# A graph layer's last, partial period: the order of block 33, the start of block 34, and a finer first part of the output pass

## The chip, the cores and the metric

The kernel runs on one core of a Trainium2 chip. The metric is the device time of one execution in microseconds. The engines named here are TensorE (PE in the profile, with its weight loads as PEld), VectorE (DVE), ScalarE (ACT), GpSimd (POOL) and the queue of SyncE (SP), which issues plain transfers.

## The reference

A layer norm with a ReLU gives 6250 node rows of 256 features. For 106,250 edges sorted by destination, the layer sums over the edges of each node a linear map of both ends' rows, in three weightings. Four 256-wide parts are then mapped by W2, scaled, batch-normalised over all nodes, and added to the input:

```python
h = jnp.maximum(_layernorm(x, axis=-1), 0.0)
z2 = jnp.concatenate([h[src], h[dst]], axis=1)
e = z2 @ W1 + b1
mean_agg = seg(e) / jnp.maximum(deg, 1.0)[:, None]
s = seg(jnp.abs(w)) + EPS
wn = w / s[dst]
dir_av = seg(e * jnp.abs(wn)[:, None])
dir_dx = jnp.abs(seg(e * wn[:, None]) - h)
out = (jnp.concatenate([h, mean_agg, dir_av, dir_dx], axis=1) @ W2 + b2) * snorm_n
out = relu((out - mu) / jnp.sqrt(var + BN_EPS) * gamma + beta)   # mu, var over the nodes
return x + (h + out)
```

## The kernel before

The sum over edges comes first and the product with W1 after it, so a block of nodes needs only three weighted sums of `h[src]` (`acc`, one set for each of two alternating blocks), the sums of the weights, and its own rows.

The edges are cut into 208 groups of 512. GpSimd gathers a group's rows with four indirect transfers into a ring of three (line 456). TensorE multiplies them with a selection matrix (`sum_group`, line 533), ScalarE copies the result to `grp` (line 713), TensorE turns it (`turn_group`, lines 544 and 545), and VectorE adds it into `acc` (`add`, line 923), which waits for the turn.

Six groups make a period. In period k the groups of block k are summed while block k - 1 is finished in six parts, one behind each group (`edge_loop`, line 265). There are 34 whole periods (0 to 33, 182 nodes a block) and a last one of four groups, for block 34 of 153 nodes. Before the change, parts 0 to 3 of block 33 stand behind the four last groups, parts 4 and 5 behind them, and then the six parts of block 34. Each engine runs its own written-out program in this order, with semaphores between them.

The parts on TensorE (`product`): 0 turns the block's own rows (line 578), 1 is their product with the lower half of W1 ("b product", line 551), 2 the products of the first two sums ("a products", line 551), 3 the third a product and the first quarter of the output product (`add_out`, line 558), 4 and 5 two more quarters, and 6 (`GROUPS`) the last quarter, which is called ahead of part 0 of the next block. On VectorE (`part`): 1 finishes the block before (`finish`, lines 950 and 954) and takes the reciprocals of this block (lines 971 to 973); 2, 3 and 4 correct one of the three sums each (`value`, lines 935, 938 and 939), part 4 with a subtraction (line 982). On ScalarE: 0 copies the turned rows (line 722), 1 copies the overlap of `acc` and adds b1 (lines 728 and 731), 5 takes the absolute value (line 736) that part 6 of TensorE waits for.

After block 34 VectorE gathers the batch statistics (line 1063 and on). Then the last pass goes over 49 chunks of 128 nodes in steps of four: ScalarE normalises (line 750, two instructions a step), TensorE turns (line 635), VectorE adds to `xh` (line 1078) and SP stores (line 381). The last chunk has 106 rows.

## Time and profile before

| | |
|---|---|
| three timed runs | 1155.47, 1155.98, 1159.93 us; median 1155.98 |
| the profiled execution | 1154.97 us, of which the span is 1153.1 us |
| busy: PE, DVE, ACT, POOL | 807.0, 653.6, 263.5, 805.6 us |
| mean granted TensorE clock | 0.918 of full speed |
| last gather issued, from the span's start | 1095.37 us |
| last pass begins (first normalisation) | 1125.01 us |

Times in rows count from the start of the span. The stretch that the diff touches runs from about 1083 us, where the last period begins, to the end of the span. Between the profiled execution's own time and its span lie 1.9 us.

### The profile page before, as it was taken

The page shows a single profiled execution, that of the slowest core. Times are in us where ns is not written, and L with a number is a line of the kernel's source. Part 1 is how long each engine was busy: PE and PEld are TensorE (multiplying, and loading weights), DVE is VectorE, ACT ScalarE, POOL GpSimd, SP SyncE. Part 2 cuts the span into 40 slices and gives each one's busy share as a digit, 9 for nine tenths or more (in the row PEclk, how much of TensorE's full clock was granted, in tenths as well). Part 3 has the DMA queues.
Part 4 walks back from the last instruction along what each step waited for, and adds up shares of the span by engine and source line. Part 5 has one row for each costly group of instructions (what it writes and reads, how often), then busy time and mean ns, then how long its engine had stood idle before and what let it go on. Part 6 is the DMA issues. An engine that isn't in the chain of part 4 may idle for free.

```text
span 1153.1 us, 17987 instructions
## 1 busy us (share of the span) xinstructions
PE 807.0 (70%) x4997; PEld 629.8 (55%) x4997; DVE 653.6 (57%) x1749; ACT 263.5 (23%) x530; POOL 805.6 (70%) x853
## 2 busy tenths in 40 slices
PE   2047787777666777778768777876777777777674
PEld 1025565566555555656556555655555556655464
DVE  6758755555555555555554555555555555555565
ACT  5744112111111111111111111111111111111106
POOL 5751777777777777777777777777777777777700
PEclk9998889888999988998998999899988988899997
DMA  9953445544445444444454555545554454544406
GB/s 290 357 179 91 131 145 144 143 141 144 142 143 143 143 140 134 134 134 142 143 140 137 143 143 142 141 143 143 142 140 143 143 143 144 142 138 129 131 10 223
DMA packets 117123, 170.81 MB, mean 148 GB/s; under 512 B 16779, under 2 KB 90477, under 8 KB 117101
## 3 DMA queue, kind: packets, MB, share of 16 engines
q0 software_dynamic: 39936, 109.11, 32.5%
q1 hardware_dynamic: 75227, 60.58, 18.0%
q10 hardware_dynamic: 1938, 0.85, 0.3%
q8 instruction: 10, 0.16, 0.1%
q14 instruction: 12, 0.10, 0.0%
HBM read 156.84 MB, written 13.64 MB: 148 GB/s over the span
## 4 chain that ended last, share of the span: by engine, by line
POOL 41%; issue 28%; PE 10%; DMA 9%; DVE 6%; ACT 3%; SPq 1%; DVEq 1%; POOLq 0%; ACTq 0%
POOL ring L456 41%; DMA ring<-h_rows,idx 8%; PE bank L533 4%; PE bank L551 2%; PE bank L558 1%; ACT y_t L750 1%; ACT y_t L665 1%; DMA h_rows<-y_t 1%; PE bank L544 1%; DVE stats L994 1%; DVE acc L923 1%; DMA xh<-in_x 1%; PE bank L545 0%; DVE stats L807 0%; DVE xh L988 0%
## 5 line engine op out<-in xcount | busy, mean ns | idle before, releaser
L456 POOL DMA_INDIRECT ring<-h_rows,idx x792 | 761.5, 962 | 269.4 <-issue 232.7
L533 PE MATMUL bank<-ring,sel 128*64 128x257 f32 x1608 | 238.9, 420 | 278.3 <-DMA ring<-h_rows,idx 246.8
L923 DVE TENSOR_TENSOR acc<-acc,bank 128x189 f32 x416 | 145.8, 351 | 309.2 <-PE bank L545 199.2
L533 PEld LDWEIGHTS bank<-ring,sel 128*64 128x64 f32 x1608 | 112.2, 143 | 353.7 <-issue 209.3
L713 ACT ACTIVATE grp<-bank 128x257 f32<-128x257 f32 x208 | 80.3, 386 | 783.3 <-PE bank L545 772.2
L558 PE MATMUL bank<-acc,w 128*128 128x182 f32 (+2 forms) x840 | 162.5, 342 | 1.4 <-ACT acc L736 1.4
L551 PE MATMUL bank<-acc,w 128*128 128x182 f32 (+2 forms) x840 | 156.4, 342 | 0.0
L551 PEld LDWEIGHTS bank<-acc,w 128*128 128x128 f32 x840 | 146.8, 215 | 0.0
L558 PEld LDWEIGHTS bank<-acc,w 128*128 128x128 f32 x840 | 144.8, 212 | 1.9 <-ACT acc L736 1.9
L544 PE MATMUL bank<-ident,grp 128*128 128x128 f32 x416 | 100.7, 328 | 17.0 <-DVE acc L923 16.8
L938 DVE TENSOR_TENSOR spread_b<-spread_b,bank 128x364 f32<-128x364 f32 (+2 forms) x105 | 55.3, 526 | 96.0 <-PE bank L551 88.4
L544 PEld LDWEIGHTS bank<-ident,grp 128*128 128x128 f32 x416 | 44.9, 151 | 109.6 <-issue 96.2
L545 PE MATMUL bank<-ident,grp 128*128 128x128 f32 x416 | 92.1, 308 | 0.0
L911 DVE TENSOR_TENSOR sel<-sel,edges_f 128x168 f32<-128x168 f32 x208 | 69.7, 335 | 27.3 <-DVE sel L908 2.5
L973 DVE RECIPROCAL inv<-inv 128x364 f32<-128x364 f32 (+2 forms) x35 | 83.5, 2385 | 1.2
L545 PEld LDWEIGHTS bank<-ident,grp 128*128 128x128 f32 x416 | 73.5, 221 | 0.0
L728 ACT ACTIVATE acc<-acc 128x1926 f32<-128x1926 f32 x34 | 61.3, 1802 | 0.1
L939 DVE TENSOR_TENSOR acc<-spread_b,inv 128x364 f32<-128x364 f32 (+2 forms) x105 | 56.2, 535 | 3.6
L551 PE MATMUL bank<-h_blk,w 128*128 128x182 f32 (+2 forms) x280 | 56.9, 353 | 0.5 <-ACT h_blk L722 0.5
L908 DVE TENSOR_TENSOR sel<-nodes_iota,edges_f 128x84 f32<-128x84 f32 x208 | 51.2, 246 | 10.4 <-PE bank L533 9.0
L935 DVE TENSOR_TENSOR spread_b<-b_rows,acc 128x364 f32<-128x364 f32 (+2 forms) x105 | 55.2, 526 | 0.2
L551 PEld LDWEIGHTS bank<-h_blk,w 128*128 128x128 f32 x280 | 50.6, 220 | 0.7 <-ACT h_blk L722 0.7
(98 smaller groups left out, 542.9 us busy)
## 6 DMA issues: line engine op xcount, KB each, us to landing
acc<-first_sums SPq DMA_DIRECT2D x34, 819.0 KB, 5.7
ring<-h_rows,idx POOLq DMA_INDIRECT x792
xh<-in_x SPq DMA_DIRECT2D x12, 512.0 KB, 9.8
h_rows<-y_t SPq DMA_DIRECT2D x12, 512.0 KB
out<-xh SPq DMA_DIRECT2D x12, 512.0 KB
h_rows_sb<-h_rows SPq DMA_DIRECT2D x33, 182.0 KB
sn<-in_node_vec SPq DMA_DIRECT2D x33, 91.0 KB, 3.4
w<-in_L_gnn_W SPq DMA_DIRECT2D x1, 1024.0 KB, 6.6
```

What stands on the lines that cost most here:

```text
L456: pool.indirect_dma_start(out=ring[:, q % RING * TILES + t, 0:D], out_offset=None, in_=h_dram, in_offset=bass.IndirectOffsetOnAxis(ap=idx[ ...
L533: last = pe.matmul(group_ps[q % 2][u * COLS:(u + 1) * COLS, :], sel[:, q % 2, t, :], early(g * TILES + t) if was_early else ring[:, q % RI ...
L544: pe.transpose(to[:, h * P:(h + 1) * P], grp[:, h * P:(h + 1) * P], ident[:, :])
L545: pe.matmul(to[:, HALVES * P:PARTS * P], grp[:, D:D + 1].to_broadcast([P, P]), ident[:, :], start=True, stop=True, skip_group_check=True). ...
L551: last = pe.matmul(to[:, ho, 0:w], weights[:, c * HALVES + h, ho * P:(ho + 1) * P], of[:, h, :], start=(start and h == 0), stop=(stop and ...
L558: last = pe.matmul(out_ps[:, ho, 0:w], w2[:, c * HALVES + h, ho * P:(ho + 1) * P], of[:, h, :], start=(c == 0 and h == 0 and ho == 0), sto ...
L713: act.activation(grp[:, :], group_ps[q % 2], ACT.Copy).then_inc(grp_kept, 1)
L728: act.activation(acc[:, 1 - b, :, 0:AHEAD], acc[:, b, :, NB:W], ACT.Copy).then_inc(acc_shifted, 1)
L911: dve.tensor_tensor(s[:, :, 1:SUMS, :], s[:, :, 0:1, :].to_broadcast([P, TILES, 2, WINDOW]), edges_f[:, ABS_W:W_ + 1, at].rearrange("p v t ...
L923: dve.tensor_tensor(to, to, turned[:, :, u, 0:SEL].rearrange("p h (v n) -> p v h n", v=SUMS), ALU.add).then_inc(added, 1)
L939: return dve.tensor_tensor(to, spread_b[:, :, 0:w], inverse_of.unsqueeze(1).to_broadcast([P, HALVES, w]), ALU.mult)
L973: dve.reciprocal(inv[:, :, 0:w], inv[:, :, 0:w]).then_inc(rows_ready, 1)
```

## The change

Three things change, all behind the main loop.

1. In the last period the parts of block 33 stand in other slots, a different table for each engine: `last_slots` says which parts follow each of the four groups. On TensorE it is (0, 1), (2), (3, 4), (5); on VectorE (0), (1), (2, 3), and part 4 stands inside the last group's code, ahead of the last two additions; on ScalarE the order of instructions stays what it was.
2. Part 0 of block 34 on TensorE, the turn of its rows, goes ahead of the last quarter of block 33's output product. VectorE's part 1 of block 34 takes the reciprocals first and finishes block 33 behind them; a semaphore of its own replaces one of the nine counted steps.
3. The last pass goes in pieces of 1, 1, 2 and then 4 chunks, so 15 pieces in place of 13.

```diff
+        pieces = [(0, 1), (1, 1), (2, 2)] + [(c, SUPER) for c in range(SUPER, full, SUPER)] + [(full, 1)]
...
-        def edge_loop(engine, group, part):
+        def edge_loop(engine, group, part, last_slots=((0, 1), (), (), (2, 3, 4, 5))):
 
             def period(k, b, n):
                 for q in range(n):
                     group(k, b, q)
-                    if not known(k, 0):
+                    if known(k, periods):
+                        for p in last_slots[q]:
+                            part(p, k - 1, 1 - b)
+                    elif not known(k, 0):
                         part(q, k - 1, 1 - b)
...
-            for p in range(rest, GROUPS):
-                part(p, periods - 1, 1)
             for p in range(GROUPS):
                 part(p, periods, 0)
...
             def product_and_last(p, j, b):
+                if known(p, 0) and known(j, periods):
+                    product(0, j, b)
+                    product(GROUPS, j - 1, 1 - b)
+                    return
...
-            edge_loop(pe, group, product_and_last)
+            edge_loop(pe, group, product_and_last, ((0, 1), (2,), (3, 4), (5,)))
...
-            edge_loop(act, group, part)
+            edge_loop(act, group, part, ((0,), (1,), (), (5,)))
...
-                    if not known(j, 0):
+                    if not known(j, 0, periods):
                         finish(j - 1, 1 - b)
...
-                    step(j, 1, dve.tensor_single_scalar(inv_abs, weight_abs, SUM_EPS, ALU.add))
+                    set_inv = dve.tensor_single_scalar(inv_abs, weight_abs, SUM_EPS, ALU.add)
+                    if known(j, periods):
+                        set_inv.then_inc(last_inv, 1)
+                        dve.wait_ge(last_inv, 1)
+                    else:
+                        step(j, 1, set_inv)
                     dve.reciprocal(inv[:, :, 0:w], inv[:, :, 0:w]).then_inc(rows_ready, 1)
+                    if known(j, periods):
+                        finish(j - 1, 1 - b)
...
                 if known(k, periods) and q == rest - 1:
+                    part(4, periods - 1, 1)
                     for m in (q - 1, q):
                         add(k * GROUPS + m, m, b)
...
-            edge_loop(dve, group, part)
+            edge_loop(dve, group, part, ((0,), (1,), (2, 3), ()))
...
-            for s in range(supers + 1):
-                n, rows = super_of(s)
-                m = slice(s * SUPER * P, s * SUPER * P + (n - 1) * P + rows)
+            for c, n in pieces:
+                m = slice(c * P, (c + n - 1) * P + piece_rows(c, n))
                 for h in range(HALVES):
                     last = act.activation(y_t[:, h, m], y_t[:, h, m], ACT.Relu, bias=bn_shift[:, h:h + 1],
                                           scale=bn_scale[:, h:h + 1])
```

The loops of TensorE, VectorE and SP over the last pass change in the same way.

VectorE in the kernel before, from the last two groups' additions on (line 923; the rows named ISA are the same additions' preparation) to the reciprocals of block 34. Rows with width 182 are those of block 33, with 153 those of block 34:

```order
L923 ISA [waits grp_turned,added]
L923 TENSOR_TENSOR acc<-acc,bank 128x9x21
L923 ISA [waits added]
L923 TENSOR_TENSOR acc<-acc,bank 128x9x21
L935 TENSOR_TENSOR spread_b<-b_rows,acc 128x364 [waits val_ready]
L938 TENSOR_TENSOR spread_b<-spread_b,bank 128x364 [waits a_done,blk_steps]
L939 TENSOR_TENSOR acc<-spread_b,inv 128x2x182 [waits blk_steps]
L935 TENSOR_TENSOR spread_b<-b_rows,acc 128x364 [waits val_ready]
L938 TENSOR_TENSOR spread_b<-spread_b,bank 128x364 [waits a_done,blk_steps]
L939 TENSOR_TENSOR acc<-spread_b,inv 128x2x182 [waits blk_steps]
L982 TENSOR_TENSOR acc<-acc,h_blk 128x2x182 [waits blk_steps]
```

VectorE in the changed kernel, from the last addition on (line 936, formerly 923), through the reciprocals (lines 984 to 991, formerly 971 to 973) and the finish of block 33 (lines 963 and 967, formerly 950 and 954), to the first correction of block 34:

```order
L936 ISA [waits added]
L936 TENSOR_TENSOR acc<-acc,bank 128x9x21
L984 TENSOR_SCALAR inv<-acc 128x153 [waits diff_ready,added]
L985 TENSOR_SCALAR inv<-acc 128x153
L991 RECIPROCAL inv<-inv 128x2x153 [waits last_inv]
L963 SCALAR_TENSOR_TENSOR y_t<-bank,small,sn 128x182 [waits out_done,sn_loaded1]
L963 SCALAR_TENSOR_TENSOR y_t<-bank,small,sn 128x182
L967 BN_STATS bn<-y_t 128x6 [waits blk_steps]
L967 BN_STATS bn<-y_t 128x6
L948 TENSOR_TENSOR spread_b<-b_rows,acc 128x2x153 [waits b_ready,rows_ready]
L951 TENSOR_TENSOR spread_b<-spread_b,bank 128x2x153 [waits a_done,blk_steps]
L952 TENSOR_TENSOR acc<-spread_b,inv 128x2x153 [waits blk_steps]
```

The seven corrections of block 33 that stood behind the last addition stand ahead of the last two groups' additions now, and the reciprocals stand ahead of the finish.

TensorE in the kernel before, from the turn of the last group (lines 544 and 545) on; line 551 is an a product, line 558 a quarter of the output product:

```order
L544 MATMUL bank<-ident,grp 128x128 [waits added,grp_kept]
L544 MATMUL bank<-ident,grp 128x128
L545 MATMUL bank<-ident,grp 128x128
L551 MATMUL bank<-acc,w 128x182 [waits b_ready]
L551 MATMUL bank<-acc,w 128x182 x3
L558 MATMUL bank<-h_blk,w 128x182 [waits blk_done]
L558 MATMUL bank<-h_blk,w 128x182 x3
L558 MATMUL bank<-acc,w 128x182 [waits val_ready]
L558 MATMUL bank<-acc,w 128x182 x3
L558 MATMUL bank<-acc,w 128x182 [waits val_ready]
L558 MATMUL bank<-acc,w 128x182 x3
L558 MATMUL bank<-acc,w 128x182 [waits abs_ready]
```

TensorE in the changed kernel, from the same place; line 588 (formerly 578) is the turn of block 34's rows, line 568 a quarter of the output product, line 561 with `h_blk` the b product of block 34:

```order
L554 MATMUL bank<-ident,grp 128x128 [waits added,grp_kept]
L554 MATMUL bank<-ident,grp 128x128
L555 MATMUL bank<-ident,grp 128x128
L568 MATMUL bank<-acc,w 128x182 [waits val_ready]
L568 MATMUL bank<-acc,w 128x182 x3
L588 MATMUL bank<-ident,h_rows_sb 128x91 [waits rows_loaded,diff_ready]
L588 MATMUL bank<-ident,h_rows_sb 128x62
L588 MATMUL bank<-ident,h_rows_sb 128x91
L588 MATMUL bank<-ident,h_rows_sb 128x62
L568 MATMUL bank<-acc,w 128x182 [waits abs_ready]
L568 MATMUL bank<-acc,w 128x182 x3
L561 MATMUL bank<-h_blk,w 128x153 [waits h_copied]
```

Of the five dense steps of block 33 that stood behind the last turn, two are left there; the turn of block 34's rows stands between them.

## Rows read from the trace of the kernel before

**Rows 1.** Page, part 4: the whole chain that ended last, by line.

```profile
POOL ring L456 41%; DMA ring<-h_rows,idx 8%; PE bank L533 4%; PE bank L551 2%; PE bank L558 1%; ACT y_t L750 1%; ACT y_t L665 1%; DMA h_rows<-y_t 1%; PE bank L544 1%; DVE stats L994 1%; DVE acc L923 1%; DMA xh<-in_x 1%; PE bank L545 0%; DVE stats L807 0%; DVE xh L988 0%
```

**Rows 2.** Chain of waits, 1099 to 1126: start us, us, what.

```profile
1102.75 0.36 DVE acc L923
...
1103.51 0.54 DVE spread_b L935
...
1107.50 0.52 ACT acc L736
...
1109.69 0.73 DVE y_t L950 x2
...
1111.37 2.08 DVE inv L973
1113.47 0.49 DVE spread_b L935
...
1118.59 0.47 ACT acc L736
```

**Rows 3.** Timeline, last groups: start, us, engine, line, work, [idle before <-releaser].

```profile
1094.85 2.63 PE L551 MATMUL bank<-acc,w 128*128 128x182 f32 x16
...
1096.35 0.53 DVE L938 TENSOR_TENSOR spread_b<-spread_b,bank 128x364 f32<-128x364 f32 x1 [2.13 <-PE bank L551]
...
1099.49 1.09 PE L533 MATMUL bank<-ring,sel 128*64 128x257 f32 x8 [2.01 <-DMA ring<-h_rows,idx]
...
1101.40 0.83 DVE L923 TENSOR_TENSOR acc<-acc,bank 128x189 f32 x2 [2.87 <-PE bank L545]
```

**Rows 4.** Timeline behind the last addition: TensorE and the copy that adds b1.

```profile
1108.06 1.50 PE L558 MATMUL bank<-acc,w 128*128 128x182 f32 x8 [0.59 <-ACT acc L736]
...
1109.39 0.88 PE L578 MATMUL bank<-ident,h_rows_sb 91*128 91x91 f32 x4
...
1110.79 1.31 PE L551 MATMUL bank<-h_blk,w 128*128 128x153 f32 x8 [0.52 <-ACT h_blk L722]
...
1112.13 0.67 ACT L731 ACTIVATE b_rows<-bank,small 128x153 f32<-128x153 f32 x2 [1.40 <-PE bank L551]
...
1116.09 2.24 PE L558 MATMUL bank<-acc,w 128*128 128x153 f32 x16
```

**Rows 5.** Windows: stretch, its length, busy (count) by engine, PEclk, DMA share, GB/s.

```profile
1095.00:1100.00 5.00, 2.99 (x23) 2.65 (x23) 1.78 (x4) 0.39 (x1) 1.01 (x2) 1.00 0.38 57
...
1125.00:1130.00 5.00, 3.42 (x16) 3.43 (x17) 1.28 (x2) 5.00 (x8) 0.00 (x0) 0.50 0.01 3
1060.00:1062.00 2.00, 2.00 (x9) 2.00 (x8) 0.01 (x1) 1.66 (x2) 1.70 (x2) 0.53 0.46 138
1130.00:1131.00 1.00, 1.00 (x11) 1.00 (x10) 0.71 (x2) 1.00 (x3) 0.00 (x0) 0.93 0.06 19
1131.00:1132.00 1.00, 1.00 (x10) 0.77 (x8) 1.00 (x2) 1.00 (x2) 0.00 (x0) 1.00 1.01 349
...
1149.00:1150.00 1.00, 0.00 (x0) 0.00 (x0) 0.00 (x0) 0.00 (x0) 0.00 (x0) 0.50 0.71 192
```

**Rows 6.** Timeline of the last pass.

```profile
1125.01 17.78 ACT L750 ACTIVATE y_t<-y_t,small 128x512 f32<-128x512 f32 x26 [0.82 <-DVE small L1069]
...
1126.58 5.43 PE L635 MATMUL bank<-ident,y_t 128*128 128x128 f32 x32 [6.17 <-ACT y_t L750]
1128.65 1.28 DVE L1078 TENSOR_TENSOR xh<-xh,bank 128x512 f32<-128x512 f32 x2 [3.68 <-PE bank L635]
1129.96 16.35 SPq L381 DMA_DIRECT2D out<-xh  x13
...
1133.63 1.09 PE L635 MATMUL bank<-ident,y_t 128*128 128x128 f32 x8 [0.32 <-ACT y_t L750]
```

**Rows 7.** Lines 750 and 1078: count, ns min/median/max, first and last start, forms.

```profile
L750 ACT ACTIVATE y_t<-y_t,small x26: 462/799/812, 1125.0 to 1142.3; 128x512 f32<-128x512 f32 x24, 128x106 f32<-128x106 f32 x2
...
L1078 DVE TENSOR_TENSOR xh<-xh,bank x25: 414/682/690, 1128.7 to 1144.4; 128x512 f32<-128x512 f32 x24, 106x256 f32<-106x256 f32 x1
```

More of the change, by code:

```diff
@@ L230, in build @@
         blk_steps = sem("blk_steps")
+        last_inv = sem("last_inv")
         val_ready = sem("val_ready")
@@ L263, in block_of @@
             return j * NB - margin, 0, NB
-        def edge_loop(engine, group, part):
+        assert rest == 4
+        def edge_loop(engine, group, part, last_slots=((0, 1), (), (), (2, 3, 4, 5))):
             def period(k, b, n):
@@ L376, in _ @@
             edge_loop(sp, group, lambda p, j, b: None)
-            for s in range(supers + 1):
-                n, rows = super_of(s)
-                sp.wait_ge(fin_ready, s + 1)
-                sp.dma_start(super_rows(out, s), xh[0:rows, super_chunks(s), :]).then_inc(out_stored, 16)
-            sp.wait_ge(out_stored, 16 * (supers + 1))
+            for i, (c, n) in enumerate(pieces):
+                rows = piece_rows(c, n)
+                sp.wait_ge(fin_ready, i + 1)
+                sp.dma_start(out[c * P:c * P + (n - 1) * P + rows, :].rearrange("(c p) n -> p c n", c=n),
+                             xh[0:rows, c:c + n, :]).then_inc(out_stored, 16)
+            sp.wait_ge(out_stored, 16 * len(pieces))
         @block.gpsimd
@@ L745, in _ @@
             act.wait_ge(bn_ready, 1)
-            for s in range(supers + 1):
-                n, rows = super_of(s)
-                m = slice(s * SUPER * P, s * SUPER * P + (n - 1) * P + rows)
+            for c, n in pieces:
+                m = slice(c * P, (c + n - 1) * P + piece_rows(c, n))
                 for h in range(HALVES):
@@ L1071, in _ @@
             dve.wait_ge(xh_steps, supers + 1)
-            for s in range(supers + 1):
-                n, rows = super_of(s)
-                dve.wait_ge(y_turned, s + 1)
+            for i, (first, n) in enumerate(pieces):
+                rows = piece_rows(first, n)
+                dve.wait_ge(y_turned, i + 1)
                 for c in range(0, n, 2):
                     m = min(2, n)
-                    to = xh[0:rows, s * SUPER + c:s * SUPER + c + m, :]
-                    last = dve.tensor_tensor(to, to, bank[2 * (s % 4) + c // 2][0:rows, 0:m * D].rearrange(
+                    to = xh[0:rows, first + c:first + c + m, :]
+                    last = dve.tensor_tensor(to, to, bank[2 * (i % 4) + c // 2][0:rows, 0:m * D].rearrange(
                         "p (c n) -> p c n", c=m), ALU.add)
```

18 lines of the change are left out of this document (10 added, 8 removed).

## The prediction

> **What bounds the kernel now.** I read the page's chain first: by line, 41% of the span is the issue of gathers on POOL [rows 1]. The diff leaves that loop alone, so only the end can move. Next the chain of waits in order of time, from the last gather on; the reader is to see there that nearly every step is VectorE's. The last additions begin at 1102.75 and the seven corrections of block 33 follow at 1103.51; the absolute value is at 1107.50, the finish of block 33 at 1109.69, the reciprocals at 1111.37, the first correction of block 34 at 1113.47 and its absolute value at 1118.59 [rows 2]. Then the timeline ahead of it, for what the engines do while they wait for gathers: TensorE stood idle 2.01 us before the last group and VectorE 2.87 us before the next-to-last addition [rows 3]. So work of block 33 stands behind the last gather though its inputs were there before it. Last the windows of the output pass: from 1131 on the DMA share is 1.01 at 349 GB/s, and it falls to 0.71 only at 1149 [rows 5]. That pass is bound by the transfers once they run.
>
> **Part 1 and 2: block 33 and the start of block 34.** Before, 1113.47 - 1103.51 = 9.96 us lie between the end of the additions and the first correction of block 34 [rows 2]. They are the corrections (1107.50 - 1103.51 = 3.99 with the handover), the absolute value, TensorE's last quarter and its handovers (1109.69 - 1107.50 = 2.19), the finish and the two small instructions ahead of the reciprocal (1111.37 - 1109.69 = 1.68), and the reciprocal (2.10).
>
> After: behind the last addition come the reciprocals and the finish alone, the same instructions in the other order, 1.68 + 2.10 = 3.78 us. The first reciprocal instruction now waits for the addition's own end, which overlapped by some 0.1 us before. So the first correction stands at 1103.51 + 0.1 + 3.78 = 1107.4, which is 6.1 us sooner, if three covers hold.
>
> Cover one, VectorE ahead of the last additions. The moved work is the second correction triple, and the third with the subtraction, 3.99 us. There is the 2.87 us idle time before the next-to-last addition, and the 2.13 us wait of the first block 33 correction for TensorE, which goes because the a products stand one group earlier [rows 3]. That is 5.0 for 3.99, so 1.0 us to spare. If it did not fit, the excess would stand on the path one for one, at most 3.99.
>
> Cover two, TensorE ahead of the last group. It gets three dense steps (third a product, two quarters) behind the next-to-last group where it had two a products, 2.63 us for both or 1.31 each [rows 3]. They would end about 1094.85 + 3.94 = 1098.8; the last group's rows land at 1099.49, so 0.7 us remains. The b product goes ahead of the first of these groups and waits 0.5 us for ScalarE's copy; it may delay that group by 0.1 to 0.2 us, which the next gather's wait hides. The gathers wait only for TensorE's sums three groups back, so POOL has nothing new to wait for. SP's two loads for block 34 keep their place and their conditions.
>
> Cover three, TensorE behind the last turn. It has one quarter of block 33 (1.3), the turn of the rows (0.5 to 0.88), the last quarter (1.3 to 1.5) and the b product (1.31), then ScalarE's copy (0.67) [rows 4]. The b product began at 1110.79 and the copy at 1112.13, 1.34 later. I put the moved a product's old start of 1102.4, right behind the turn of the last group in the timeline, under the quarter: 1102.4 + 1.2 + 0.5 + 1.2 = 1105.3 for the b product (weight loads overlap, so a step costs about 1.2 back to back), + 1.34 + 0.67 = 1107.3 for the end of the copy. VectorE wants it at 1107.4. This is a tie, and the dear ends of the prices (0.88 and 1.5) would cost 0.6 us. TensorE's seven dense steps of block 34 took 1110.79 to 1118.33 (1116.09 + 2.24), 7.54 us [rows 4]; from 1105.3 they end at 1112.85, and the absolute value, 6.1 sooner than 1118.59 and 0.5 long, at 1113.0. It just fits. The last quarter of block 33 waits for an absolute value that ScalarE can do right behind its copy of the last group, so it is early, and the reciprocals' wait for the subtraction of block 33 has long been met.
>
> So this part brings 6.1 at most; I take 6.0, with 5.2 as the low end while the clock holds. It was 1.00 in 1095 to 1100 [rows 5], and TensorE has more to do there than before.
>
> **Part 3: the last pass in pieces.** Count from the first normalisation, 1125.01. Before, one step is two instructions of 512 columns, 0.706 apart ((17.78 - 0.46 - 0.37) / 24) and 0.80 long; VectorE begins at 3.64 and SP issues the first store at 4.95 [rows 6]. Data runs from 1131 on, that is some 1.0 after the issue [rows 5]. One step's store is 524 KB, at 340 GB/s 1.54 us, so the second step's data begins near 7.5, and the rest follows without a break.
>
> After: an instruction of 128 columns is shorter by (799 - 462) / 406 = 0.83 ns a column [rows 7], so they start 0.39 apart, and those of 256 columns 0.49. The first piece is normalised at 0.87, the third begins at 1.54, the first piece of four at 2.52, and that is done at 4.02; the second step before was done at 2.92. The small pieces cost ScalarE 1.1 us. TensorE's clock was 0.50 in 1125 to 1130 and 0.93 in 1130 to 1131 [rows 5]; eight turns took 2.07 at the lower level (1126.58 to VectorE's 1128.65) and 1.09 at the upper [rows 6]. The first store then goes out at about 2.1 (two turns 0.7, one addition of 0.41 [rows 7]), 2.9 us sooner. But four chunks last the transfers 1.54 us in all, and the piece of four behind them is turned from 4.1 on: at the upper clock it is ready for SP at 4.1 + 1.1 + 1.3 = 6.5, at the lower at 4.1 + 2.1 + 1.3 = 7.5. The transfers have run dry by then, so its data starts 1.0 later, at 7.5 to 8.5, against 7.5 before. From there on the same 45 chunks are bound by the transfers. So the early store is given back, and this part costs 0 to 1.0 us; I take 0.5, since the clock rose near 1130, and as far behind the first turn that would be in the middle of this piece.
>
> Here the Trainium skill, page "TensorE: Matmul & The Clock Gate", section "HAM oscillation — how this bites in real kernels", speaks against the change: TensorE that gets its work in short bursts with waits between runs at the half clock. By it all four first pieces run at the lower clock, and the cost is the upper end, 1.0 us. The trace agrees as far as the 0.50 behind the idle time at the start of the pass goes [rows 5]; no row shows such small bursts.
>
> **The sum.** 6.0 - 0.5 = 5.5 us, range 4.2 to 6.1. Against the profiled execution, 1154.97 (its span 1153.1 and 1.9 around it), that is 1149.5. The median shown is 1.0 us above that execution; on its footing it is 1150.5. I forecast 1150.0, between the two.
>
> **Rivals.**
> - TensorE becomes the bound. For it: the tie in cover three. Against it: its steps there run back to back in the trace. With the dear prices and one more handover of 0.3, 0.9 us goes: 6.0 - 0.9 - 0.5 = 4.6, 1150.9.
> - The early first store carries to the end. For it: the transfers are the bound, and they start 2.9 sooner. Against it: ScalarE and TensorE don't deliver the next piece sooner. 6.0 + 2.9 = 8.9, 1146.6.
> - Block 33 doesn't get out ahead of the last additions, so the change doesn't do what it says: the third triple slips past them. For it: 1.0 us of room. Against it: both releasers are early by 1 us. 6.0 - 3.99 = 2.0, with part 3 1.5: 1154.0.
> - The stores' fixed cost adds up. 13 stores ran in a row at share 1.01 [rows 5], which says that it doesn't; if each of the first three small ones held the queues for the 1.0 seen at the first issue beside its own data, they would still be through at 7.7, so by rows nothing is lost. By the Trainium skill, page "DMA: Bandwidth & Descriptors", section "Anatomy of one DMA — SWDGE (gpsimd) path", a transfer has a fixed 2 us beside its bytes, which it gives for another issuing engine; taken in series, three small stores would hold the transfers to about 9.3, an estimate by that page, and the time would be some 1151.5.
> - Slower: the granted clock falls to its lower level (1.2 in place of 2.4 GHz) behind the last turn. It fell so amid busy work, to 0.53 in 1060 to 1062 [rows 5]. All of TensorE's steps from 1102.4 to the end of block 34 would double: 2.9 + 7.5 + 1.3 = 11.7 more, less 0.4 of slack: 11.3 - 5.5 = 5.8 slower, 1161. It decides from where half of that stretch runs so. Against it: 1.00 in 1095 to 1100 with less work than now.
>
> **Chances.** Forecast 0.68, TensorE the bound 0.12, early store carries 0.08, doesn't get out ahead 0.05, fixed cost 0.04, slower 0.03. About 0.5%, 5.8 us, is what a measurement of this kernel can tell from no change, so the line is 1150.2. The forecast's own range is 1149.0 to 1151.2, and a little over half of it lies below the line: 0.37, and with the early store 0.45 faster. The rest of the forecast and three rivals are within: 0.52. Slower 0.03. The range is 1147.9 to 1152.2, which takes in both footings, TensorE as the bound and part of the early store.
>
> **What would show it.** Right: in the changed trace the reciprocals follow the last addition at once, the first correction of block 34 follows the finish of block 33 without a wait for ScalarE's copy, and the first normalisation comes 5.5 to 6.1 us sooner; the first store goes out some 2 us behind it, then the transfers pause before the first piece of four, and the span ends 28 to 29 us behind the first normalisation, where it was 28.1. Wrong: a wait of VectorE for that copy or for an a product of over 0.5 us; an idle time of VectorE ahead of the last additions that is gone; transfers without a pause from the first store on; a clock under 1.00 in the 15 us behind the last gather.

## The result, and the profile after

The changed kernel takes 1152.87 us, the median of nine runs (1151.12 to 1155.63). The kernel before takes 1156.7 over its nine runs. The ratio is 0.9967, with a 95% interval from 0.9956 to 0.9978: 3.8 us faster, 2.5 to 5.1 by the interval. Forecast were 1150.0 and a range up to 1152.2, so the time lies just outside the range, on the forecast's side of no change. The profiled execution took 1152.44 us, its span 1150.3.

All comparisons of traces below cut the end of the span in the same places: the issue of the last gather, the start of the last addition instruction of the last two groups ("the additions"), the first correction of block 34, and the first normalisation of the last pass. The stretch from the last gather to the first normalisation is called the stage, the rest to the end of the span the pass. The timeline of GpSimd gives the first cut, of the kernel before and then of the changed one:

```profile
1095.37 0.94 POOL L456 DMA_INDIRECT ring<-h_rows,idx  x1 [0.30 <-issue]
```

```profile
1096.53 1.03 POOL L466 DMA_INDIRECT ring<-h_rows,idx  x1 [0.30 <-issue]
```

The chain of waits of the changed kernel, 1090 to 1125 (start us, us, what), gives the rest, and answers to [rows 2]:

```profile
1093.35 1.81 ACT acc L742
...
1095.37 0.36 DVE acc L936
...
1103.19 0.35 DVE acc L936
...
1104.31 1.24 PE bank L568 x8
1105.55 0.71 PE bank L588 x4
1106.26 1.43 PE bank L568 x8
1107.69 1.05 PE bank L561 x8
1108.76 0.68 ACT b_rows L745 x2
...
1109.53 0.49 DVE spread_b L948
...
1114.65 0.47 ACT acc L750
...
1121.06 4.04 ACT y_t L763 x8
```

The seven corrections of block 33 are gone from behind the last addition, and block 34's first correction (line 948) comes at 1109.53, where it was at 1113.47. Between the last two groups' additions (the pair at 1103.19 is the next-to-last) and that correction the chain now runs through TensorE and ScalarE, not through VectorE. The stage takes 1121.06 - 1096.53 = 24.53 us, and took 1125.01 - 1095.37 = 29.64: 5.1 shorter. The pass takes 1150.3 - 1121.06 = 29.24, and took 1153.1 - 1125.01 = 28.09: 1.15 longer. Together that is 4.0 us. The span shrank by 2.8 only, because the last gather was issued 1.16 later. Over all traces here that issue lies between 1094.6 and 1099.7, also among kernels in which it has the same program ahead of it, so it is not counted as the change's own. The timed 3.8 agrees with the 4.0.

The windows of the changed kernel show what went otherwise than forecast (columns as in [rows 5]): the stretch ahead of the last groups, one behind them, the start of the pass and its end.

```profile
1085.00:1088.00 3.00, 3.00 (x14) 2.24 (x11) 0.32 (x1) 0.39 (x1) 2.12 (x3) 0.50 0.31 89
...
1108.00:1112.00 4.00, 4.00 (x33) 4.00 (x32) 3.44 (x9) 0.67 (x2) 0.00 (x0) 1.00 0.00 0
...
1126.00:1129.00 3.00, 3.00 (x16) 3.00 (x15) 1.42 (x3) 3.00 (x5) 0.00 (x0) 0.50 0.26 87
1129.00:1130.00 1.00, 1.00 (x10) 1.00 (x9) 1.00 (x2) 1.00 (x3) 0.00 (x0) 0.86 0.61 206
1130.00:1131.00 1.00, 1.00 (x10) 0.82 (x9) 1.00 (x3) 1.00 (x3) 0.00 (x0) 1.00 0.97 319
1131.00:1146.00 15.00, 7.67 (x58) 6.01 (x57) 10.60 (x18) 8.95 (x14) 0.00 (x0) 0.90 1.02 337
1146.00:1147.00 1.00, 0.00 (x0) 0.00 (x0) 0.00 (x0) 0.00 (x0) 0.00 (x0) 0.50 0.71 196
1147.00:1148.00 1.00, 0.00 (x0) 0.00 (x0) 0.00 (x0) 0.00 (x0) 0.00 (x0) 0.50 0.14 40
1148.00:1149.00 1.00, 0.00 (x0) 0.00 (x0) 0.00 (x0) 0.00 (x0) 0.00 (x0) 0.50 0.12 41
```

In 1085 to 1088 the granted clock was 0.50, the lower of its two levels. In the pass it was 0.50 until 1129, and the transfers came to full rate near 1130, nine us behind the first normalisation, with four chunks gone ahead of that; before it was six us, with none gone [rows 5]. The last four rows show that the transfers end at two very different rates, which the experiments take up.

### The profile page after: what moved, and what is told of

Read it like the earlier page. It is cut to its first block, busy times and chain, and to the rows that moved or that the text cites. A ratio compares the mean times of both kernels' runs of the same rounds, so it can differ in the third digit from the quotient of the medians.

```text
span 1150.3 us, 17997 instructions
## 1 busy us (share of the span) xinstructions
PE 813.7 (71%) x4997; PEld 633.0 (55%) x4997; DVE 653.4 (57%) x1750; ACT 265.0 (23%) x534; POOL 807.2 (70%) x853
## 4 chain that ended last, share of the span: by engine, by line
POOL 42%; issue 29%; PE 10%; DVE 6%; DMA 6%; ACT 4%; DVEq 1%; SPq 1%; POOLq 0%; ACTq 0%
POOL ring L466 42%; DMA ring<-h_rows,idx 5%; PE bank L543 4%; PE bank L561 2%; PE bank L568 2%; ACT y_t L763 2%; ACT y_t L679 1%; DMA h_rows<-y_t 1%; DVE acc L936 1%; PE bank L554 1%; DVEq L1044 1%; DVE stats L1014 1%; DVE spread_b L951 1%; ACT acc L742 1%; PE bank L555 1%
## 5 line engine op out<-in xcount | busy, mean ns | idle before, releaser
L543 PE MATMUL bank<-ring,sel 128*64 128x257 f32 x1608 | 241.4, 423 | 268.9 <-DMA ring<-h_rows,idx 217.9
L561 PE MATMUL bank<-h_blk,w 128*128 128x182 f32 (+2 forms) x280 | 60.2, 368 | 0.6 <-ACT h_blk L736 0.6
L561 PEld LDWEIGHTS bank<-h_blk,w 128*128 128x128 f32 x280 | 54.0, 232 | 0.7 <-ACT h_blk L736 0.7
```

The lines of the kernel that those rows point to most:

```text
L543: last = pe.matmul(group_ps[q % 2][u * COLS:(u + 1) * COLS, :], sel[:, q % 2, t, :], early(g * TILES + t) if was_early else ring[:, q % RI ...
L561: last = pe.matmul(to[:, ho, 0:w], weights[:, c * HALVES + h, ho * P:(ho + 1) * P], of[:, h, :], start=(start and h == 0), stop=(stop and ...
```

## The experiments

Two questions were put to the chip. Where is the 1 us that the stage lacks of its 6.0: is it the clock's fall ahead of the last groups, or is TensorE behind the last turn the new bound in every execution? And what do the pieces cost, and through what: ScalarE's own lost time, the lower clock at their start, or the stores? Each edit is against the changed kernel unless it says otherwise. The table gives what the traces show, in us, between the cuts; the clock in it is the lowest of the 3 us that lie some 8 to 11 ahead of the last gather's issue. Each row is one trace. The timed intervals of most single edits overlap that of the changed kernel, so what an edit is worth is read from the traces.

| run | clock there | stage | of it, last gather to the additions | additions to the first correction of 34 | pass |
|---|---|---|---|---|---|
| before | 1.00 | 29.6 | 7.8 | 10.3 | 28.1 |
| changed | 0.50 | 24.5 | 8.5 | 4.5 | 29.2 |
| steps of four | 1.00 | 23.6 | 7.6 | 4.5 | 28.1 |
| pieces alone | 1.00 | 29.3 | 7.5 | 10.2 | 28.9 |
| clock up | 0.50 | 24.6 | 8.6 | 4.5 | 29.4 |
| last store split | 1.00 | 23.6 | 7.6 | 4.5 | 27.1 |
| clock up, shorter | 1.00 | 23.6 | 7.6 | 4.5 | 28.1 |
| clock held | 1.00 | 23.9 | 7.9 | 4.5 | 29.8 |
| four and split | 0.50 | 24.5 | 8.5 | 4.5 | 26.1 |
| slots alone | 1.00 | 24.8 | 7.6 | 5.7 | 29.0 |
| start of 34 alone | 1.00 | 27.9 | 7.9 | 8.5 | 28.9 |
| four, split, clock up | 1.00 | 23.9 | 7.8 | 4.6 | 25.6 |
| pieces, split, clock up | 1.00 | 23.7 | 7.7 | 4.5 | 26.7 |
| four, split, clock both | 1.00 | 23.6 | 7.5 | 4.6 | 25.1 |

### Steps of four: the first two parts without the pieces

```diff
-        pieces = [(0, 1), (1, 1), (2, 2)] + [(c, SUPER) for c in range(SUPER, full, SUPER)] + [(full, 1)]
+        pieces = [(c, SUPER) for c in range(0, full, SUPER)] + [(full, 1)]
```

> The new order of block 33 and 34 with the old last pass (13 steps). Theory A (the pieces themselves cost about 1.1 us, as the span behind the first normalisation grew from 28.1 to 29.2 us): 28.1 +- 0.4 us from the first normalisation to the end of the span, and a time 1.1 us under the changed kernel's, some 0.9957 of the kernel before. Theory B (the pieces are neutral and the 1.1 us are the level of one execution): 28.7 to 29.5 us there, and 0.9967 as the changed kernel. From the issue of the last gather to the first normalisation both expect 23.6 to 24.6 us (24.5 changed, 29.6 before).

Measured: 1150.12 us, ratio 0.9954 (0.9936 to 0.9973). The pass is back at 28.1, as in the kernel before, so the pieces cost 1.1. The stage is 23.6, 6.0 shorter than before. What differs from the changed kernel is the clock ahead of the last groups (windows, then the timeline behind them):

```profile
1084.00:1088.00 4.00, 3.44 (x26) 3.04 (x26) 2.80 (x11) 0.86 (x2) 3.09 (x4) 1.00 0.44 135
```

```profile
1098.73 1.09 PE L543 MATMUL bank<-ring,sel 128*64 128x257 f32 x8 [0.67 <-DMA ring<-h_rows,idx]
...
1100.63 0.83 DVE L936 TENSOR_TENSOR acc<-acc,bank 128x189 f32 x2 [0.76 <-PE bank L555]
...
1106.99 0.48 DVE L948 TENSOR_TENSOR spread_b<-b_rows,acc 128x306 f32<-128x306 f32 x1 [0.38 <-ACT b_rows L745]
```

TensorE waited 0.67 us for the last group's rows and VectorE 0.76 for the turn: the covers that the prediction counted (0.7 and 1.0) are there.

Not all of the 6.0 belongs to the change. TensorE starts on the last group's rows 1098.73 - 1094.92 = 3.8 us behind the issue of the last gather, and in the kernel before 1099.49 - 1095.37 = 4.1 behind it [rows 3]. It waits for the rows in both, so they landed 0.3 sooner here. That changes from trace to trace with either order of block 33: the first line is from "pieces alone", which has the old slots (last gather issued at 1095.95, 3.8), the second from "four, split, clock up", which has the new ones (1094.79, 4.1).

```profile
1099.75 1.09 PE L539 MATMUL bank<-ring,sel 128*64 128x257 f32 x8 [0.23 <-DMA ring<-h_rows,idx]
```

```profile
1098.90 1.09 PE L546 MATMUL bank<-ring,sel 128*64 128x257 f32 x8 [0.85 <-DMA ring<-h_rows,idx]
```

With rows that land as late as before, the stage is the 23.9 of that second trace, and the gain 5.7. With rows that land at 3.8 in both, it is 29.3 ("pieces alone") against 23.6, again 5.7. The stretch from the additions to the first correction lost as much (10.3 to 4.5). So 5.7 is the change's own.

In the changed kernel's timeline the covers are not there:

```profile
1086.86 2.12 PE L568 MATMUL bank<-acc,w 128*128 128x182 f32 x8
...
1095.37 0.84 DVE L936 TENSOR_TENSOR acc<-acc,bank 128x189 f32 x2 [2.12 <-ACT acc L742]
...
1100.70 1.09 PE L543 MATMUL bank<-ring,sel 128*64 128x257 f32 x8
1103.19 0.83 DVE L936 TENSOR_TENSOR acc<-acc,bank 128x189 f32 x2
...
1109.53 0.48 DVE L948 TENSOR_TENSOR spread_b<-b_rows,acc 128x306 f32<-128x306 f32 x1 [0.38 <-ACT b_rows L745]
```

A quarter of the output product took 2.12 us at the lower clock, and 1.40 in "steps of four". TensorE's next steps came later for it, and behind them ScalarE's copy of the overlap of `acc` (line 742, at 1093.35 in the chain above). VectorE's addition waited 2.12 for that copy, until 1095.37, 1.16 ahead of the last gather's issue; in "steps of four" the same addition stands 2.94 ahead of it. So it came 1.8 later, and from there VectorE waits for no engine up to the pair of additions at 1103.19. With the room of 0.76 taken off, 1.0 us is left, and that pair comes 0.95 later than in "steps of four" (6.66 for 5.71 behind the last gather's issue). Both traces show the same wait of 0.38 for ScalarE's copy of the b product.

### Pieces alone: the third part on the kernel before

The list `pieces` and the four engines' loops over it, put into the kernel before; nothing else of the change.

```diff
+        pieces = [(0, 1), (1, 1), (2, 2)] + [(c, SUPER) for c in range(SUPER, full, SUPER)] + [(full, 1)]
...
-            for s in range(supers + 1):
+            for c, n in pieces:
```

> The kernel before with the last pass in pieces of 1, 1, 2, 4 and nothing else. Theory A: 29.0 to 29.4 us from the first normalisation to the end of the span, a time of 1.001 of the kernel before. Theory B: 28.1 us there and 1.000. A third theory, that the first store's 2.9 us carry to the end: 25.5 us and 0.9975.

Measured: 1158.08 us, ratio 1.0012 (1.0 to 1.0024). The pass takes 28.9, 0.8 more than with steps of four, and the stage is that of the kernel before (29.3). The pieces don't help without the first two parts either. Two windows:

```profile
1132.00:1133.00 1.00, 1.00 (x11) 0.82 (x8) 1.00 (x3) 1.00 (x3) 0.00 (x0) 1.00 0.00 0
...
1134.00:1135.00 1.00, 0.68 (x7) 0.45 (x5) 1.00 (x3) 1.00 (x3) 0.00 (x0) 1.00 1.04 339
```

The transfers had run dry by 1132, though stores had gone out before, and were at full rate in 1134.

### Clock up: TensorE kept busy ahead of the pass

Twenty matmuls into a bank that nobody reads, behind the last quarter of block 34's output product, so that the clock is up at the first turn of the pass. The shorter form, further down, has eleven.

```diff
             product(GROUPS, periods, 0)
 
+            for _ in range(20):
+                pe.matmul(bank[0][:, 0:D], ident[:, :], w1[:, 0, :], start=True, stop=True, skip_group_check=True)
```

> The changed kernel with 20 more matmuls of 256 columns on TensorE, whose result nothing reads, between block 34 and the last pass, so that the granted clock is still at its upper level at the first turn. Theory A1 (half of the pieces' cost is the lower clock while the first four pieces are turned): the first piece of four goes to its store at 6.5 us behind the first normalisation in place of 7.4, and the pass takes 28.2 to 28.4 us. Theory A2 (ScalarE's 1.1 us alone set it): the pass stays at 29.2. If the matmuls are still running at the first turn the pass is longer by the overlap.

Measured: 1152.75 us, ratio 0.9971 (0.9961 to 0.9981), and the pass 29.4. This run tells nothing of the clock's price, because the matmuls themselves took too long (timeline, TensorE; the profile counts each of the twenty as two):

```profile
1115.74 8.80 PE L642 MATMUL bank<-w,ident 128*128 128x256 f32 x40
```

They end at 1124.54, and the first normalisation was at 1120.51, so the first turn of the pass came 3.9 us behind it. The stage, though, is a second case of the clock's fall: 0.50 ahead of the last groups, and 24.6.

### Clock up, shorter: eleven matmuls

```diff
-            for _ in range(20):
+            for _ in range(11):
```

> As the run with 20 more matmuls ahead of the last pass, with 11: there each took 0.44 us, and they ended 3 us behind the time at which the first turn could begin, so that run told nothing. Theory A1 (the lower clock in the first turns is half of what the pieces cost): the first piece of four goes to its store at 6.4 us behind the first normalisation in place of 7.4, and the pass takes 28.1 to 28.4 us in place of 29.2. Theory A2 (ScalarE's added 1.1 us alone): 29.0 to 29.3.

Measured: 1151.81 us, ratio 0.9963 (0.9949 to 0.9977), stage 23.6 and pass 28.1. The matmuls end at 1121.97, and the clock stays up through the pieces (windows; the first normalisation is at 1121.82):

```profile
1122.00:1126.00 4.00, 1.62 (x9) 0.91 (x10) 1.53 (x3) 4.00 (x9) 0.00 (x0) 1.00 0.19 66
1126.00:1128.00 2.00, 1.68 (x14) 1.45 (x15) 0.96 (x2) 2.00 (x4) 0.00 (x0) 1.00 0.39 131
1128.00:1129.00 1.00, 0.68 (x6) 0.45 (x5) 0.88 (x2) 1.00 (x2) 0.00 (x0) 1.00 0.00 0
1129.00:1130.00 1.00, 0.83 (x8) 0.59 (x6) 0.88 (x3) 1.00 (x3) 0.00 (x0) 1.00 0.73 246
```

Against the changed kernel's 29.2 the pass gains 1.1 from the clock. But the transfers still run dry in 1128 to 1129. With TensorE at full clock and ScalarE busy all the time, ScalarE delivers the first piece of four too late: TensorE waits 0.76 us for it at the first turn of that piece. So the pieces' cost and the clock's are two separate ones.

### Last store split

The last store has 106 rows. Here it goes out as one of 96 and one of 10 rows.

```diff
-                sp.dma_start(out[c * P:c * P + (n - 1) * P + rows, :].rearrange("(c p) n -> p c n", c=n),
-                             xh[0:rows, c:c + n, :]).then_inc(out_stored, 16)
...
+                cut = rows // 16 * 16
+                sp.dma_start(out[c * P:c * P + (n - 1) * P + cut, :].rearrange("(c p) n -> p c n", c=n),
+                             xh[0:cut, c:c + n, :]).then_inc(out_stored, 16)
+                if cut < rows:
+                    sp.dma_start(out[c * P + cut:c * P + rows, :], xh[cut:rows, c, :]).then_inc(out_stored, 16)
```

> The changed kernel with the last store of 106 rows cut in two, 96 and 10 rows. In both traces the DMA share is 0.13 for the last 3 us, two of sixteen engines. If those two carry the last store alone and everybody waits for them, the end of the span comes 2.0 to 2.6 us sooner (0.998 of the changed kernel). If these 3 us are the completion of the stores before and not the last store's data, nothing changes (within 0.4 us).

Measured: 1150.0 us, ratio 0.9945 (0.9932 to 0.9958). The pass takes 27.1, 2.1 less than in the changed kernel. Windows at the end:

```profile
1148.00:1149.00 1.00, 0.00 (x0) 0.00 (x0) 0.00 (x0) 0.00 (x0) 0.00 (x0) 0.50 1.01 294
1149.00:1150.00 1.00, 0.00 (x0) 0.00 (x0) 0.00 (x0) 0.00 (x0) 0.00 (x0) 0.50 0.32 97
```

In the changed kernel the share stood at 0.14 and 0.12 for the last store, at 40 GB/s, which is two of sixteen engines. Here it falls from 1.01 to 0.32 in the next us, and the span ends at 1150.4. The Trainium skill, page "DMA: Bandwidth & Descriptors", section "Why a DMA increments its semaphore by 16 and not by 1", says that a transfer is spread over the largest number of engines up to 16 that divides the slowest dimension of both its sides. By that rule 106 rows get two engines, 96 get sixteen and 10 get ten. The traces agree for the 106 rows, with the share of 0.12 to 0.14; no row shows the 10 rows by themselves.

### Clock held ahead of the last groups

Four matmuls that nobody reads, ahead of each of five groups of the last two periods.

```diff
                 pe.wait_ge(sel_ready, g + 1)
+                if known(g, 198, 199, 201, 203, 204):
+                    for _ in range(4):
+                        pe.matmul(bank[q % 2][:, 0:D], ident[:, :], w1[:, 0, :], start=True, stop=True,
+                                  skip_group_check=True)
```

> The changed kernel with four more matmuls of 256 columns (1.8 us, read by nothing) ahead of each of the groups 198, 199, 201, 203 and 204, in TensorE's waits for gathers. Theory C (in the changed trace the clock was 0.50 from 1085 to 1088, which put the copy of block 33's rows, the shift of acc and with it all of VectorE's chain late by 2 us, and the room of 1.0 us did not cover it): no such dip, and 23.5 to 23.8 us from the last gather's issue to the first normalisation, as in the two runs whose traces have no dip there (23.6). Rival D (VectorE's moved work is too long by itself): 24.6 us whatever the clock does.

Measured: 1150.46 us, ratio 0.9948 (0.9929 to 0.9967). The clock is 1.00 from 1084 to 1088, and the stage 23.9, 0.6 less than in the changed kernel and 0.3 more than in "steps of four", since the last additions come 0.3 later. The last rows landed 4.1 behind the gather's issue here, and the added matmuls take up VectorE's room themselves: it has no idle time ahead of those additions either. So the run shows the loss smaller without the fall, and not the covers restored.

The pass of 29.8 is the longest of all, 0.6 above the changed kernel's with the same code there. Up to 26 us behind the first normalisation the two traces are alike, with a DMA share of 0.65 and 0.66 in the last of these us; the 0.6 lies behind that, where the last store ends (share 0.18, 0.15 and 0.10 in the three us from 1147.7 on, and 0.13, 0.13 and 0.05 in the changed kernel). Why it took longer stays open.

### Four and split together

The edits of "steps of four" and of "last store split".

> The new order of blocks 33 and 34, the old last pass in steps of four, and the last store cut into 96 and 10 rows. If the two findings add up: 25.9 to 26.2 us from the first normalisation to the end (28.1 less 2.1), 23.6 to 24.6 ahead of it, and 0.9930 to 0.9940 of the kernel before. If the split's gain is only there because the pieces are (the transfers pause early on): 27.5 to 28.1 and 0.9955.

Measured: 1147.81 us (1146.68 to 1148.38), ratio 0.9927 (0.991 to 0.9945). The pass takes 26.1: the 28.1 of steps of four less 2.0, so the two gains add. The clock fell ahead of the last groups in this trace too (0.50 in 1085 to 1087), and the stage is 24.5. Of the nine traces of kernels with the new slots and no matmuls added among the groups, three show that fall, at a stage of 24.5 to 24.6; of the six that don't, five have 23.6 to 23.9, and the sixth, the next run, has the second part of the change undone.

### Slots alone: block 33 moved, block 34 started as before

The table of slots stays; the turn of block 34's rows stands behind the last quarter again and the finish ahead of the reciprocals.

```diff
-                if known(p, 0) and known(j, periods):
-                    product(0, j, b)
-                    product(GROUPS, j - 1, 1 - b)
-                    return
...
-                    if not known(j, 0, periods):
+                    if not known(j, 0):
...
-                    if known(j, periods):
-                        finish(j - 1, 1 - b)
```

> The changed kernel without its second part: block 34's rows are turned behind the last quarter of block 33's product again, and VectorE finishes block 33 ahead of the reciprocals. By the prediction's terms the finish then waits for TensorE's last quarter, which starts 1.3 us behind the last turn: the first correction of block 34 comes 1.3 us later than in the changed kernel, 24.9 to 25.9 us from the last gather to the first normalisation. Rival: the second part brings nothing, since TensorE's b product bounds both orders: 23.6 to 24.6 us.

Measured: 1152.72 us, ratio 0.9973 (0.9961 to 0.9985). The stretch to the first correction is 5.7 where the whole change has 4.5: the second part is worth 1.2, and 1.3 was expected. The timeline of VectorE shows what it removes:

```profile
1101.72 0.84 DVE L932 TENSOR_TENSOR acc<-acc,bank 128x189 f32 x2 [0.52 <-PE bank L555]
...
1104.10 0.72 DVE L959 SCALAR_TENSOR_TENSOR y_t<-bank,small,sn 128x182 f32<-128x182 f32 x2 [1.55 <-PE bank L568]
...
1105.78 2.07 DVE L983 RECIPROCAL inv<-inv 128x306 f32<-128x306 f32 x1
1107.88 0.48 DVE L944 TENSOR_TENSOR spread_b<-b_rows,acc 128x306 f32<-128x306 f32 x1
```

The finish (line 959) waits 1.55 us for TensorE's last quarter. In the changed kernel the reciprocals fill that time. Line 944 needs no wait here, where the changed kernel waits 0.38: the new order uses up all of TensorE's lead.

### Start of 34 alone: the old slots

```diff
-                    if known(k, periods):
-                        for p in last_slots[q]:
-                            part(p, k - 1, 1 - b)
-                    elif not known(k, 0):
+                    if not known(k, 0):
                         part(q, k - 1, 1 - b)
...
+            for p in range(rest, GROUPS):
+                part(p, periods - 1, 1)
...
-                    part(4, periods - 1, 1)
```

> The changed kernel with block 33's parts in their old slots: only the start of block 34 is new (its rows turned sooner, its reciprocals ahead of the finish), and the pieces. Worked out from the trace of before: the corrections and the subtraction of block 33 stand behind the last addition again (4.0 us), but the reciprocals fill the wait for TensorE's last quarter. From the last addition to the first correction of block 34: 8.5 us, where it was 10.27 before and 4.5 in the changed kernel; 27.8 us from the last gather to the first normalisation. Rival: the two parts need each other and this one alone brings nothing: 10.2.

Measured: 1156.7 us, ratio 0.9995 (0.9983 to 1.0007). The stage is 27.9 where 27.8 was expected, so 1.7 shorter than before, and the pass 28.9. Timed, the 1.7 and the pieces' cost come to nothing that can be told from no change. The clock's fall appears in this trace some 4 to 7 us ahead of the last gather, and the additions stand at 7.9 as before the change: with block 33 still behind them, VectorE's idle time takes the delay up (2.99 us of it are left ahead of the next-to-last addition). So a fall near the last groups did no harm with the old slots here. With the new ones it depends on the place: in "pieces, split, clock up" below it stood 13 us ahead of the last gather, 0.54 in 1084 to 1086, and the stage was 23.7. No trace here has the old slots and a fall 8 to 11 us ahead.

### Three more with the store split

All three have the split last store and the eleven matmuls ahead of the pass. The first has steps of four, the second the pieces, the third steps of four and, of "clock held", this:

```diff
-                    for _ in range(4):
+                    for _ in range(3):
```

> New order, steps of four, split last store, and the 11 more matmuls ahead of the last pass. With the clock up the eight turns of the first step take 1.1 in place of 2.1 us, so the first store goes out 1.0 sooner and the transfers run from there without a pause: 25.1 us from the first normalisation to the end (26.1 without the matmuls). Rival: ScalarE's pace of 1.41 us a step is then the bound: 25.6 or more.

> The same with the pieces of 1, 1, 2, 4. If the pieces are no gain even at the upper clock: 26.0 us from the first normalisation to the end, 0.9 more than with steps of four. If the early start pays once the clock is up: under 25.1.

> The run with steps of four, split store and matmuls ahead of the last pass, with three more matmuls ahead of each of the groups 198, 199, 201, 203 and 204. With four of them the wait for the last gathers was kept free of the lower clock but the last addition came 0.3 us later; with three 23.6 us from the last gather to the first normalisation whatever the phase of the clock, and a time of 0.991 of the kernel before. Rival: the more matmuls delay the sums and bring nothing on the median.

Measured: 1148.09 us, ratio 0.9923 (0.9908 to 0.9937); 1150.1, 0.9936 (0.9922 to 0.995); 1149.88, 0.9935 (0.992 to 0.9949). In the first the clock was up ahead of the pass and fell again within it (windows):

```profile
1114.00:1121.00 7.00, 5.58 (x30) 4.66 (x29) 3.92 (x10) 2.61 (x5) 0.00 (x0) 1.00 0.00 0
1122.00:1125.00 3.00, 3.00 (x16) 2.86 (x15) 2.03 (x4) 3.00 (x5) 0.00 (x0) 0.50 0.43 146
```

In the second it fell to 0.50 in 1127 to 1130. So the matmuls don't hold the clock in every execution. In the last of the three they did, with the shortest pass of all, 25.1:

```profile
1121.00:1130.00 9.00, 6.31 (x45) 4.86 (x43) 5.68 (x12) 8.17 (x13) 0.00 (x0) 1.00 0.35 115
```

That gives the pieces' price at the upper clock. Steps of four take 25.1 with the split store, or 27.2 with the 2.1 of the split put back; pieces took 28.1 at the same clock. With the lower clock at the start of the pass it was 28.1 against 28.9 to 29.2. It is about 1 us at either level. The last kernel's good stage and pass don't show in its median, which is not below those of "four and split" and of the first of the three. Its last gather was issued at 1098.3, theirs at 1095.4 and 1094.8. In the traces it is not the matmuls among the groups that delay the gathers: the last 40 gathers, those of all groups from 198 on, take 51.1 us from issue to issue here and 50.3 in "clock held", and 50.3 to 51.3 in the twelve traces without such matmuls. This execution was late before it came to them.

The version that beats both kernels is "four and split", or the same with eleven matmuls: 0.9927 and 0.9923 don't tell them apart, and both intervals lie below that of the changed kernel (0.9956 to 0.9978).

## Why the prediction was partly right

**The removed work: right.** Between additions and first correction stood 6.1 us that would go. From the additions to the first correction, 10.27 became 4.53 in the changed kernel and 4.5 to 4.6 in the others with both parts, 5.7 to 5.8 less. What is missing to 6.1 is the wait under cover three. In most traces in which the clock holds, the stage is 6.0 shorter, the value taken; but 0.3 of that is luck, because the last rows landed sooner there than in the trace of before.

**Cover one: the step that failed.** The prediction gave VectorE 1.0 us to spare ahead of the last additions, worked out from the durations of the trace of before, whose clock was 1.00 there, and took the cover as held. While the clock holds it does hold: in the six traces with the new slots, no matmuls among the groups and no such fall, VectorE waits 0.76 to 1.07 us there. In the profiled execution the clock was 0.50 for 3 us of that stretch, the 1.0 was used up, and the additions stood at 8.5 for 7.8. That 0.6 is what lies between the 5.7 above and the measured 5.1.

It is a matter of the execution: "steps of four", with the same code up to the pass, has the idle time and 23.6. The prediction named the lower clock only as a rival behind the last turn, at 5.8 us the wrong way. There it was 1.00, as the window of 1108 to 1112 shows. The stretch in which it fell lies ahead of the last gather, and the prediction put no price on that. That the fall causes the loss rests on the three traces with it and the six without, on the delay that can be followed through them ("steps of four"), and less on "clock held", where 0.6 came back but the fall may also have been absent by chance. How often it happens over all timed executions was not counted.

**Cover two: right while the clock holds.** TensorE had 0.67 us to spare ahead of the last group, as "steps of four" shows, for the 0.7 forecast, and none where the clock had fallen.

**Cover three: the tie was lost, at 0.4 us.** The dear ends of the prices came true (timeline of the changed kernel):

```profile
1105.38 0.87 PE L588 MATMUL bank<-ident,h_rows_sb 91*128 91x91 f32 x4
1106.18 1.50 PE L568 MATMUL bank<-acc,w 128*128 128x182 f32 x8
```

They were 0.88 and 1.50 in [rows 4], and the tie was priced with 0.5 and 1.2. VectorE waits 0.38 or 0.39 us for the b copy in every run that has both parts, whatever the clock did before. That is the 6.1 less the 5.7. The sign of right that the first correction follows the finish without a wait for that copy failed by as much, and the sign of wrong, a wait of over 0.5, did not come. In the stage of 23.6 the rows that landed 0.3 sooner hide it. TensorE is now the bound there, by 0.38 and not by the 0.9 of the rival.

**Part 3: mis-sized.** The term was 0.5 and measured 1.15. Its working held, step by step (timeline of the changed kernel, last pass):

```profile
1121.06 18.88 ACT L763 ACTIVATE y_t<-y_t,small 128x128 f32<-128x128 f32 x30 [0.83 <-DVE small L1090]
...
1123.24 20.23 SPq L390 DMA_DIRECT2D out<-xh  x15
...
1127.16 1.28 DVE L1099 TENSOR_TENSOR xh<-xh,bank 128x512 f32<-128x512 f32 x2 [1.58 <-PE bank L649]
```

The first store goes out 2.18 behind the first normalisation (2.1 forecast), and ScalarE's 30 instructions take 18.88 where 26 took 17.78 [rows 6], the 1.1 forecast. The third line is the piece of four, whose store is issued at 7.41, near the 7.5 of the lower clock:

```profile
1128.47 0.38 SPq L390 DMA_DIRECT2D out<-xh  x1
```

The transfers pause ahead of it, as forecast. Both ends of the term held against the 28.1 of before: with the clock up through the pieces the pass took 28.1 ("clock up, shorter"), a cost of 0, and with the lower clock 29.2, the upper end and 0.15 more. What failed is the choice of 0.5 between them, for a clock that rises in the middle of the piece of four. That piece was turned by 1127.16, and the clock was 0.50 until 1129, 8 us behind the first normalisation, where it had been 5 before. In "pieces alone" and "start of 34 alone" it rose some 6 us behind, about when the turns of that piece end, and the pass took 28.9.

The 0 also set pieces at the upper clock against steps of four at the lower: at one and the same clock the pieces cost about 1, through ScalarE, as the shorter clock run and the last of the three show.

The Trainium skill's page "TensorE: Matmul & The Clock Gate", section "HAM oscillation — how this bites in real kernels", stood for the upper end by its rule on short bursts. The trace of the changed kernel agrees with it, with 0.50 until 1129. In "clock up, shorter" the clock stood at 1.00 through the same bursts, behind eleven matmuls, so there the bursts alone did not bring it down.

**The rivals.** The early store did not carry to the end (the transfers ran dry), block 33 did get out ahead, and no row needs a store's fixed cost. **The signs.** The sign of right that the reciprocals follow the last addition held, and the first normalisation came 5.1 sooner, counted from the last gather, where 5.5 to 6.1 were named. The span ends 29.24 behind it, just over the 28 to 29 named. The sign of wrong that VectorE's idle time ahead of the last additions is gone came true, and it points at the step that failed.

**The sum.** 5.1 - 1.15 = 4.0 in place of 6.0 - 0.5 = 5.5, and the profile's 2.8 is 4.0 less the later gather. The footing, 1155.5 between two readings, was 1.2 below the 1156.7 that nine runs gave. So of the 2.9 us between 1150.0 and 1152.87, 1.2 is the footing, 0.65 part 3, and about 0.9 the stage: 0.6 cover one, in a trace where it was lost, and 0.3 the tie of cover three, of whose 0.4 the step from 6.1 to 6.0 had allowed 0.1. The footing alone would have left the time in the range, at 1156.7 - 5.5 = 1151.2; the mis-sized terms took it out.

## What to carry to other kernels

Work that waits behind the last arrival though its inputs are there was worth nearly its full length when moved, 5.7 of 6.1 us here. But moving it uses up idle time that had taken up delays before: room counted in a trace with the full clock is not there in an execution where the clock falls, so it should be priced at both levels. A gain that two traces show should be checked for what else differs between them, as with the rows that landed 0.3 us sooner. Cutting the first step of a pipelined pass finer starts it sooner, and gained nothing here, where the engine that feeds the transfers pays for each instruction. At the end of a kernel, look at the share of the very last transfer: one uneven row count cost more here than the third part of the change.

## What the runs showed of the hardware

A store of 106 rows ran at 40 GB/s on 0.12 to 0.14 of the DMA engines, where the stores before it ran at 337 GB/s and a share of 1.02; cut into 96 and 10 rows it saves 2.0 to 2.1 us in two pairs of kernels. The clock's level differs between executions of nearly the same program at the same place, ahead of the last groups and at the pass; 0.6 to 0.9 us of the stage and 1.0 to 1.2 of the pass hung on it. Where TensorE waited for the last gather's rows, it started on them 3.8 to 4.2 us behind the gather's issue, in either order of block 33. Of the four traces with eleven matmuls ahead of the pass, the clock stayed up through its first 8 us in two and fell again in two.
